# One kernel of attention and a routed mixture of experts: set-up in two streams, masks in one transfer a tile and ahead of the routing weights, bias products last, the last turn in halves

**Profile.** How to read it: one execution, slowest core, us unless ns; L and a number is a source line. 1 busy time by engine, 2 the same in 40 slices (tenths; PEclk the granted TensorE clock), 3 DMA queues, 4 the chain that set the end, 5 groups by cost and what they waited for, 6 DMA issues and landing times. The chain is left out here.

```text
span 418.0 us, 6563 instructions
## 1 busy us (share of the span) xinstructions
PE 360.6 (86%) x2512; PEld 149.3 (36%) x2536; DVE 308.0 (74%) x406; ACT 310.6 (74%) x364; POOL 128.9 (31%) x124
## 2 busy tenths in 40 slices
PE   0574779989999989999989988999999979999984
PEld 0130223433333433434333333344433333444432
DVE  5678856599888866789989997799986840183924
ACT  1486635567699978666668999868798979689792
POOL 3435793002205663000300278303202872004000
PEclk9998569689899999999999999999999999999998
DMA  7000441000000000000005400000000000000001
GB/s 278 0 1 3 113 154 51 2 2 0 2 1 2 0 2 1 2 2 0 2 10 160 149 1 27 0 2 15 12 2 1 2 0 2 0 2 2 0 2 50
DMA packets 8253, 10.96 MB, mean 26 GB/s; under 512 B 1512, under 2 KB 5696, under 8 KB 8224
## 3 DMA queue, kind: packets, MB, share of 16 engines
q1 hardware_dynamic: 7776, 10.18, 7.5%
q10 hardware_dynamic: 448, 0.38, 0.3%
HBM read 9.39 MB, written 1.13 MB: 25 GB/s over the span
## 5 line engine op out<-in xcount | busy, mean ns | idle before, releaser
L1010 DVE TENSOR_REDUCE half_max<-psum 128x2 f32<-128x1024 f32 x128 | 156.4, 1222 | 51.2 <-PE psum L476 43.9
L747 ACT ACTIVATE probs<-psum 128x1024 f16<-128x1024 f32 x128 | 131.1, 1024 | 53.1 <-PE psum L491 47.0
L667 ACT ACT_TABLE_LOAD x60 | 77.0, 1283 | 3.8 <-issue 2.7
L592 PE MATMUL psum<-hid,w_hi 128*128 128x512 f16 x160 | 62.7, 392 | 6.5 <-ACT beta L778 2.8
L476 PE MATMUL psum<-k_all,q_all 32*128 32x512 f16 x256 | 51.9, 402 | 12.8 <-DVE half_max L1010 10.4
L596 PE MATMUL psum<-hid,w_lo 128*128 128x512 f16 x160 | 62.8, 393 | 0.0
L594 PE MATMUL psum<-hid,w_hi 128*128 128x512 f16 x160 | 62.8, 393 | 0.0
L491 PE MATMUL psum<-q_less,k_all 32*128 32x512 f16 x256 | 51.1, 389 | 5.6 <-ACT probs L747 4.6
L1255 POOL CAST g<-g 128x512 f16<-128x512 f32 x32 | 24.7, 774 | 93.6 <-ACT g L766 91.9
L506 PEld LDWEIGHTS psum<-v_all,probs 128*128 128x128 f16 x1024 | 38.9, 96 | 34.0 <-issue 17.9
L1068 DVE TENSOR_TENSOR hid<-g,mask 128x2048 f16<-128x2048 f16 x32 | 41.2, 1311 | 9.8 <-PE psum L596 9.3
(11 more groups left out here) (149 smaller groups left out, 470.1 us busy)
## 6 DMA issues: line engine op xcount, KB each, us to landing
mask<-choice_rows SPq DMA_DIRECT2D x32, 128.0 KB, 3.5
route_w<-weight_rows SPq DMA_DIRECT2D x4, 512.0 KB, 4.3
out<-cur SPq DMA_DIRECT2D x4, 256.0 KB, 2.0
beta<-in_w SPq DMA_DIRECT2D x1, 768.0 KB, 6.1
x_tok<-in_x SPq DMA_DIRECT2D x2, 256.0 KB, 4.3
alpha<-in_w SPq DMA_DIRECT2D x1, 512.0 KB, 6.9
w<-in_w SPq DMA_DIRECT2D x1, 384.0 KB, 7.3
w<-in_w ACTq DMA_DIRECT2D x1, 336.0 KB, 4.1
```

The costliest lines, as they stand in the source:

```text
L592: mm(psum[:, n, :], w_hi[:, a:a + P], hi, start=False, stop=False)
L667: nc.scalar.add_instruction(mybir.InstLoadActFuncSet(name=nc.get_next_instruction_name(), act_func_set_id=sets[0], engine=mybir.EngineType ...
L747: nc.scalar.activation(probs[:, slot, :, :], psum[:, XB:XB + 2, :], ACT.Exp, scale=HD ** -0.5).then_inc(*act0.one("exp", U, n))
L1010: V.tensor_reduce(half_max[:, pr, n // 2, :, n % 2], psum[:, MAXB:MAXB + 2, :], AXX, ALU.max).then_inc(*vec0.one("max", U, n))
```

**Old kernel.**

| | before |
|---|---|
| time, median of 2 runs | 413.58 us (411.9 to 415.26) |
| the profiled execution's own time | 420.03 us |
| its span | 418.0 us |
| TensorE busy | 360.6 us (86%) |
| VectorE busy | 308.0 us (74%) |
| ScalarE busy | 310.6 us (74%) |
| GpSimd busy | 128.9 us (31%) |
| ScalarE table loads | 60, 77.0 us |

**Reference program.**

```python
logits = _gelu(xf @ w_r1 + b_r1) @ w_r2 + b_r2
top_p, top_i = jax.lax.top_k(softmax(logits), 2)       # then top_p / sum(top_p)
v, integrated = zeros, xf
for _ in range(2):
    ctx = concat([integrated, v])
    shared_ctrl = _gelu(ctx @ w_s1 + b_s1) @ w_s2 + b_s2
    x_shared, v_shared = _inl(shared_ctrl, integrated, v, mu)
    hidden = _gelu(einsum('tc,tch->th', ctx_e, w1) + b1)      # w1, b1, w2, b2 of the chosen expert
    ctrl = einsum('th,tho->to', hidden, w2) + b2
    x_r, v_r = _inl(ctrl, x_e, v_e, mu)                       # then weighted by top_p and summed
    x_next, v_next = (sw * s + (1 - sw) * r for s, r in ((x_shared, x_r), (v_shared, v_r)))
    halt = sigmoid(_gelu(x_next @ w_h1 + b_h1) @ w_h2 + b_h2)
    refined = _gelu(x_next @ w_f1 + b_f1) @ w_f2 + b_f2
    integrated, v = integrated + halt * refined * integration_weight, v_next

def _inl(ctrl, x, v, mu):
    alpha, beta, gate = sigmoid(ctrl[:D]), softplus(ctrl[D:2*D]), sigmoid(ctrl[2*D:])
    v_next = alpha * v - beta * (x - mu)
    return x + 0.1 * gate * v_next, v_next
```

**Patch.** Set-up becomes one stream for each batch (S for the first, T for the second), so the second batch's normalisation and routing have places of their own in the orders; all four order strings are new. ScalarE turns the second part of the weights into float16 after the first batch's transpose, and loads the function table of gelu ahead of that. The choices are kept in memory so that both masks of an expert lie together; a mask tile comes in one transfer of 256 KB for both of its experts, where it took two of 128 KB. The masks of both chunks are sent as soon as the choices are kept, ahead of the wait for the routing weights; the biases' parts are sent before the choices. The bias product, with its waits, is the last of each group of products, where it was the first. In the last turn, `(3, 1)`, everything from the last part of the gated sum to the store is done in two halves of 256 columns (`pieces`); the refined values are taken from PSUM ahead of the halting ones.

```diff
+def pieces(c, it):
+
+    n = 2 if (c, it) == TURNS[-1] else 1
+    return [slice(h * CH // n, (h + 1) * CH // n) for h in range(n)]
...
-        choice_rows = nc.dram_tensor("choice_rows", (B, 2, E, S), BF16).ap()
+        choice_rows = nc.dram_tensor("choice_rows", (B, 2, E, 2, CH), BF16).ap()
...
             def masks(c):
-                lane, b, tokens = c % 2, c // 2, chunk(c % 2)
+                lane, b = c % 2, c // 2
                 for m in range(MC):
-                    for half in range(2):
-                        sp.dma_start(mask[64 * half:64 * half + 64, lane, m],
-                                     choice_rows[b, :, 2 * m + half, tokens].unsqueeze(0).to_broadcast(
-                                         [64, 2, CH])).then_inc(mask_loaded[lane][m], 16)
+                    rows = choice_rows[b, c % 2, 2 * m:2 * m + 2].rearrange("h s c -> h (s c)")
+                    sp.dma_start(mask[:, lane, m].rearrange("p s c -> p (s c)"),
+                                 rows.unsqueeze(1).to_broadcast([2, 64, 2 * CH])
+                                 ).then_inc(mask_loaded[lane][m], 16)
 
...
-            def keep(b):
+            def keep_choice(b):
                 sp.wait_ge(*act0.at("choice", b))
-                sp.dma_start(choice_rows[b].rearrange("s e (t p) -> (s e t) p", p=P), choice[:, b, :]
+                sp.dma_start(choice_rows[b].rearrange("c e s (t p) -> (c e s t) p", p=P), choice[:, b, :]
                              ).then_inc(choice_kept[b], 16)
+                sp.wait_ge(choice_kept[b], 16)
+
+            def keep_weight(b):
                 sp.wait_ge(*act0.at("weight", b))
                 sp.dma_start(weight_rows[b].rearrange("s (t p) -> (s t) p", p=P), weight[0:2 * TB, b, :]
                              ).then_inc(weight_kept[b], 16)
+                sp.wait_ge(weight_kept[b], 16)
 
...
-            keep(0)
-            sp.wait_ge(choice_kept[0], 16)
-            masks(0)
             sp.wait_ge(*pool0.at("b2_bf"))
-            routes(0)
             for s in range(2):
                 for p in range(3):
                     at = 32 * s + 8 * p
                     sp.dma_start(b2_part[at:at + E, s, :], b2_bf[:, p, :]).then_inc(part_loaded, 16)
-            sp.wait_ge(weight_kept[0], 16)
+            keep_choice(0)
+            masks(0)
+            routes(0)
+            masks(1)
+            keep_weight(0)
             weights(0)
-            masks(1)
             weights(1)
-            keep(1)
-            sp.wait_ge(choice_kept[1], 16)
+            keep_choice(1)
             routes(1)
-            sp.wait_ge(weight_kept[1], 16)
+            keep_weight(1)
...
                                 yield
                                 continue
-                            if kind == "beta" and j == 1:
-                                pe.wait_ge(part_loaded, 96)
-                                pe.wait_ge(route_loaded[c // 2], 96)
-                                pe.wait_ge(*pool0.at("w_lo", 4))
-                            mm(psum[:, n, :], b2_part[:, j - 1, o:o + P], route[:, tokens],
-                               start=True, stop=False)
                             for m in range(MC):
                                 if kind == "beta" and j == 1:
+                                    if m == 0:
+                                        pe.wait_ge(*pool0.at("w_lo", 4))
                                     pe.wait_ge(*vec0.at("masked", c, it, m))
                                 a = W2 + m * 3 * D + o
                                 hi, lo = (hid[:, m, part, j - 1, :] for part in range(2))
-                                mm(psum[:, n, :], w_hi[:, a:a + P], hi, start=False, stop=False)
+                                mm(psum[:, n, :], w_hi[:, a:a + P], hi, start=m == 0, stop=False)
                                 yield
                                 mm(psum[:, n, :], w_hi[:, a:a + P], lo, start=False, stop=False)
                                 yield
-                                last = mm(psum[:, n, :], w_lo[:, a:a + P], hi, start=False,
-                                          stop=m == MC - 1)
+                                mm(psum[:, n, :], w_lo[:, a:a + P], hi, start=False, stop=False)
                                 if m == MC - 1:
-                                    last.then_inc(*pe0.one(kind, c, it, j))
-                                yield
...
+                                    if kind == "beta" and j == 1:
+                                        pe.wait_ge(part_loaded, 96)
+                                        pe.wait_ge(route_loaded[c // 2], 96)
+                                    mm(psum[:, n, :], b2_part[:, j - 1, o:o + P], route[:, tokens],
+                                       start=False, stop=True).then_inc(*pe0.one(kind, c, it, j))
...
+                        for h, part in enumerate(pieces(c, it)):
+                            width = part.stop - part.start
+                            for k in range(2):
+                                n = take("f1", c, it, k, h)
+                                if k == 0:
+                                    pe.wait_ge(*vec0.at("next", c, it, h))
+                                mm(psum[:, n, 0:width], w32[:, F1 + k * P:F1 + k * P + P], nxt[lane][:, part],
+                                   start=True, stop=True).then_inc(*pe0.one("f1", c, it, k, h))
+                                yield
+                            n = take("h1", c, it, h)
+                            mm(psum[:, n, 0:width], w32[:, H1:H1 + P], nxt[lane][:, part],
...
+            def setup(b):
+                use(SQRT)
+                act.wait_ge(*vec0.at("var_eps", b))
+                nc.scalar.activation(std16[:, b * TB:(b + 1) * TB], std16[:, b * TB:(b + 1) * TB],
+                                     ACT.Sqrt).then_inc(*act0.one("root", b))
+                yield
+                if b == 0:
+                    high(0)
+                    yield
+                act.wait_ge(*pe0.at("xT", b))
+                nc.scalar.activation(xn[:, b * S:(b + 1) * S], bank16(banks.of("xT", b)), ACT.Copy
+                                     ).then_inc(*act0.one("xT", b))
+                yield
+                if b == 0:
+                    use(GELU_TANH)
+                    high(1)
+                    yield
+                for c in (2 * b, 2 * b + 1):
...
+                        for h, some in enumerate(pieces(c, it)):
+                            if it:
+                                vec.wait_ge(*vec0.at("share_w", c, 1))
+                                vec.wait_ge(*act0.at("gate", c, 1, 2))
+                                V.scalar_tensor_tensor(al[:, 2, some], ga[:, 2, some], 1.0, al[:, 2, some],
+                                                       ALU.add, ALU.mult
+                                                       ).then_inc(*vec0.one("gated", c, 1, 1, h))
+                                yield
+                            vec.wait_ge(*vec0.at("gated", c, it, 1, h))
+                            V.tensor_tensor(nx[:, some], nx[:, some], al[:, 2, some], ALU.add
+                                            ).then_inc(*vec0.one("sum_1", c, it, h))
+                            yield
...
+            def normed():
+                pool.wait_ge(*vec0.at("var_eps", 1))
+                G.tensor_tensor(xn_tok[:, TB:TILES], x_tok[:, TB:TILES],
+                                mean16[:, TB:TILES].unsqueeze(2).to_broadcast([P, TB, D]),
+                                ALU.subtract).then_inc(*pool0.one("centred"))
...
```

More of the change, by code:

```diff
@@ L69 @@
     "pe": (
[L70 to L79, removed]
@@ L368, in _ @@
             for n in range(TILES // 4):
[L369 to L372, removed]
+                b = n // 2
+                for h, tokens in enumerate(pieces(n, 1)):
+                    t = slice(tokens.start // P, tokens.stop // P)
+                    at = slice(4 * (n % 2) + t.start, 4 * (n % 2) + t.stop)
+                    sp.wait_ge(*vec0.at("sum", n, h))
+                    sp.dma_start(out[b].rearrange("(p t) d -> p t d", t=TB)[:, at, :],
+                                 result[n % 2][:, t, :]).then_inc(stored[n], 16)
             for n in range(TILES // 4):
-                sp.wait_ge(stored[n], 16)
+                sp.wait_ge(stored[n], 16 * len(pieces(n, 1)))
         @block.tensor
@@ new lines, in setup @@
+            def setup(b):
+                n = take("xT", b)
+                pe.wait_ge(w16_loaded, 16)
+                pe.wait_ge(*(pool0 if b else vec0).at("xn", b))
+                for t in range(TB):
+                    last = nc.tensor.transpose(bank16(n)[:, t * P:(t + 1) * P],
+                                               xn_tok[:, b * TB + t, :], w16[:, A_ID:A_ID + P])
+                last.then_inc(*pe0.one("xT", b))
+                yield
+                for c in (2 * b, 2 * b + 1):
+                    n = take("r", c)
+                    if c % 2 == 0:
```

(281 more changed lines are left out.)

327 lines of the change are left out of this document (85 added, 242 removed).

**After the run.** The kernel now needs 4.8% more time.

The changed kernel takes 435.19 us (median of 11 runs, 433.97 to 438.41) against 416.45 us before (median of 10): 1.048 times as long (95% interval 1.044 to 1.053), 19 us slower. The forecast was 405. The profiled execution before lies 3.6 us above its median, the changed one 2.2.

The account below looks back on a forecast made before the run. TensorE, busy 360.6 of 418.0 us, was taken to bound the kernel. Gains of 5.5 (start), 0.5 (clock) and 2.5 us (end) sum to 8.5 of 413.6, so 405 us; no range but a slower side of 415, even 423.

Parts of the forecast that it names:

- the masks can go 5 us earlier: First 60 us: masks can go about 2 us after the choices, 5 us earlier; not won whole, as maxima stand between.
- the start: First 60 us, up to the first expert product: it starts 5 to 6 us earlier, counted as 5.5 us in the sum.
- the forecast's other term there: Before the first expert product: TensorE idles 2.79 us since the bias product stands ahead; putting bias last removes 2.8 us.
- The maxima between: VectorE, before the first expert product: maxima of about 1.9 us each keep the masks' 5 us from being won whole.
- The halves: Last tile's end, 12.4 us: two halves overlap TensorE, ScalarE and VectorE; 2 to 3 us left after fixed instruction costs.
- the sum: Whole kernel: 5.5 (start) + 0.5 (clock) + 2.5 (end) = 8.5 us of 413.6, so 405 us.
- The forecast's way to the slower side: Middle 300 us: new order waits on ScalarE or VectorE 10 us more, 415 us; longer lower clock, even 423; no chance given.

**Why the prediction was wrong.**

The forecast was 405 us, 8.5 less than before; the kernel took 435, 19 more.

**The main cause: the new mask transfers use 2 of the 16 DMA engines.** The forecast took it that a mask tile in one transfer of 256 KB arrives as fast as in two of 128 KB, and priced only when it is sent; the new shape had no term in its sum. But the new transfer reads 2 rows, each for 64 partitions, and its outermost dimension is 2. With masks queued without a gap the DMA share was 0.13, which is 2/16, at 47 to 50 GB/s. The trace's DMA records show two packets of 2 KB under way at 91% of the moments from 62 to 72 us and three at the others, where with 16 rows outermost 13 to 20 were under way from 54 to 56 us. 256 KB at 49 GB/s take 5.3 us, so eight tiles take 43, and the share does stay at 0.13 until 85 us, 43 us after the first mask was issued. Putting two transfers of 64 partitions back ("fast masks" below), with everything else as changed, brought 406.3 us; the new transfers alone in the kernel before cost 16 to 18 us (432.1 us; the choices were 2 us late there ahead of any changed step, which may be a part of it); and one transfer with 16 rows outermost, of the same size, ran at a share of 0.51, with 1.01 at its height, and took 410.1 us in spite of seven more writes of the choices. The Trainium skill, page "DMA: Bandwidth & Descriptors", in the section on why a DMA increments its semaphore by 16, says that a DMA is split over the largest number of engines, at most 16, that divides the outermost dimension of both sides. By that rule 2 engines work here and 16 with 64 or 16 rows outermost; the share of 0.13 agrees, and so does the 1.01 with 16 rows.

**What turned slow masks into a standstill: the queue order.** The change sends both chunks' masks ahead of the routing weights, and the forecast saw only the masks gain by it. The second chunk's masks are not needed early, the weights are: they were read back at 87.0 us, and TensorE stood still for 18.2 us, from 77.4 to 95.5. From the first expert product to the last one's end the changed kernel took 349.3 us, against 327.4 with fast masks; with the 7.4 us by which the first one came later, that is the whole of the 29 us between the two. With the weights moved ahead of the second chunk's masks, and the masks still slow, the kernel took 413.9 us. With fast masks the changed order is harmless. The old order does not save slow masks either: there the biases' parts stood behind them, and the kernel took 432.1 us. The granted clock was 0.54 between 80 and 100 us, close to the lower of the two levels (1.2 GHz), after TensorE had stood still; some of the 21 us that this move gains may be that, which no run separates.

**The step "the masks can go 5 us earlier" also failed by itself.** It took the choices to be ready as before, and put the second batch's moved normalisation and ScalarE's early table loads at 1 us. They went to memory at 40.15 us instead of 34.54: VectorE has the second choice at 35.5 us instead of 32.8, TensorE transposes the choices at 37.0 instead of 33.5, and ScalarE then copies the second batch's transpose and loads a table (1.05 and 1.28 us) before it copies them out at 39.9. The masks started 0.4 us earlier, not 5. With fast masks the first expert product started at 54.0 us instead of 56.3, so the start was worth 2.3 us and not 5.5. This is the forecast's other term there: the bias product's place ahead of the expert products, which it counted at 2.8 us. With the bias last TensorE went from the shared control products, which ran at 53.5 us instead of 52.9, to the expert products with no such wait. The row of the kernel before puts that wait down to ScalarE's beta, but with the bias last the expert products ran ahead of that step (54.0 against 55.8 us), so it was not that. For the masks' start there is nothing left. In the kernel before the first masked tile was ready at 47.6 us, 8.7 us ahead of the first expert product, so that product did not wait for it even there. The maxima between, put at 1.9 us each, take 1.22 us on VectorE; 1.9 is the distance from one to the next.

**The halves were mis-sized: 2.5 us forecast, 1.4 at best.** With fast masks the kernel took 406.3 us with them and 407.5 us without, within the spread. From the last expert product's end to the end of the span it took 24.5 us without them. With them it took 23.1 us in the two runs where the granted clock stayed at the upper level there, and 24.9 in the changed kernel and with fast masks, where the clock fell to 0.72 over 6 us. On VectorE an operation of 256 columns takes 0.42 us and one of 512 columns 0.69, so two halves of an addition cost 0.84 us against 0.69; that this is what eats most of the overlap's gain is argued, not shown.

**What was right, and what was luck.** The rest of the change does pay: with fast masks it gains about 8 us. That this is what the sum said is luck, since it comes from where the forecast expected nothing. The forecast held that the change can only pay in the first 60 us and at the end. But from the first expert product to the last one's end the kernel before took 337.8 us, in 21.5 of which TensorE was idle; it took 336.2 with the new transfers in the old orders, and 325.7 to 327.4 in the four runs that have the new orders and no standstill. So the new orders, with the bias products last, gain about 9 us there. Which part of them does it was not tried. The forecast's way to the slower side, waits in the middle 300 us, did not happen: most of the time was lost before 100 us.

**What to carry to other kernels.**

Merging transfers changes their shape: look at the outermost dimension of both sides, and keep it a multiple of 16 (16 and 64 were fast here, 2 was slow), or the transfer may run on few of the DMA engines however large it is. When transfers move ahead in a queue, ask what now stands behind them and when that is needed, at the rate that they really run. A DMA share that stays at a simple fraction such as 2/16 while the queue is full is the sign to look for.

**What was unexpected of the hardware.**

Slow transfers in a queue also hold up the engine that issues. The masks in one transfer of 2 rows took 0.50 us to issue at the least, 3.26 in the median and 7.34 at the most, where the transfers for 64 partitions took 0.45 to 0.60 and those with 16 rows 0.51 to 1.09; the small write of the routing weights behind them took 5.68 us to issue instead of 0.33. That engine is then late for all that it sends afterwards.
